# Two experts run densely over all tokens, the others in gathered blocks

**Profile.** One profiled execution on the slowest core, in us unless ns is written; L12 is line 12 of the kernel. 1 busy time (PEld: TensorE's weight loads), 2 busy tenths in 40 slices (PEclk: granted clock), 3 DMA queues, 4 the chain that ended last, 5 costly groups with the idle time before them and its releaser, 6 DMA issues.

```text
span 147.5 us, 3136 instructions
## 1 busy us (share of the span) xinstructions
PE 139.9 (95%) x995; PEld 110.2 (75%) x996; DVE 91.4 (62%) x236; ACT 71.2 (48%) x138; POOL 52.2 (35%) x67
## 2 busy tenths in 40 slices
PE   6769999999898999999999999999999999999991
PEld 7648676776575878888898877888878888678771
DVE  2756556345899969999872645653234322499993
ACT  3563184365744646046697665566655666200000
POOL 7806211000000020004742767667575576560000
PEclk9999999999999999999999999999999999999999
DMA  4999999999994999930772265867788999976954
GB/s 144 283 319 304 401 364 414 408 389 414 416 410 173 268 392 356 395 142 0 181 223 96 89 204 181 309 229 228 282 268 276 276 373 365 324 290 225 374 212 142
DMA packets 16912, 41.09 MB, mean 279 GB/s; under 512 B 2465, under 2 KB 2721, under 8 KB 16769
## 3 DMA queue, kind: packets, MB, share of 16 engines
q1 hardware_dynamic: 10336, 21.23, 41.1%
q0 software_dynamic: 3776, 12.59, 25.6%
q10 hardware_dynamic: 2784, 7.08, 12.4%
HBM read 31.98 MB, written 8.91 MB: 277 GB/s over the span
## 4 chain that ended last, share of the span: by engine, by line
PE 66%; DMA 12%; DVE 9%; issue 5%; ACT 4%; POOL 1%; SPq 1%; DVEq 0%; POOLq 0%
PE bank L1060 23%; PE bank L1269 20%; PE bank L1280 9%; PE bank L1254 5%; DMA xT_raw<-in_xT 4%; DMA y_rows<-y_ring,slot_row 4%; DMA low_sb<-y_rows 4%; PE bank L1127 2%; PE bank L1137 2%; DVE x_sb L1021 1%; DVE xt_ring L760 1%; PE bank L1146 1%; ACT xT_h L512 1%; DVE x_sb L1027 1%; DVE xT_l L729 1%
## 5 line engine op out<-in xcount | busy, mean ns | idle before, releaser
L1269 PE MATMUL bank<-xgT_sb,w_now 128*128 128x128 f32 x288 | 35.2, 275 | 0.1
L1269 PEld LDWEIGHTS bank<-xgT_sb,w_now 128*128 128x128 f32 x288 | 33.6, 192 | 0.8 <-issue 0.8
L471 POOL DMA_INDIRECT xg_sb<-xt_rows,slot_tok x22 | 21.6, 984 | 20.5 <-DVE slot_tok L897 12.7
L477 POOL DMA_INDIRECT y_rows<-y_ring,slot_row x18 | 19.5, 1083 | 15.5 <-DVE y_ring L954 14.9
L946 DVE SCALAR_TENSOR_TENSOR hT_sb<-bank,b_now,glT_sb 128x128 f32<-128x128 f32 x18 | 6.3, 350 | 24.2 <-ACT glT_sb L639 22.6
L629 ACT COPY w_now<-w_sb 128x1024 f32 x18 | 18.9, 1048 | 1.8 <-DVEq L911 1.8
L621 ACT COPY xgT_sb<-bank 128x512 f32<-128x512 f32 x18 | 10.5, 585 | 17.9 <-PE bank L1254 17.0
L1280 PE MATMUL bank<-w_sb,hT_sb 128*128 x36 | 18.3, 595 | 0.0
L954 DVE COPY y_ring<-bank 128x512 f32<-128x512 f32 x18 | 12.4, 691 | 6.9 <-PE bank L1280 6.8
L1254 PEld LDWEIGHTS bank<-ident,xg_sb 128*128 128x128 f32 x72 | 8.9, 141 | 8.1 <-issue 7.9
L1060 PE MATMUL bank<-xtT_h,sw_h 128*128 128x512 f32 x32 | 13.2, 412 | 0.1
(11 more groups left out here) (188 smaller groups left out, 244.4 us busy)
## 6 DMA issues: line engine op xcount, KB each, us to landing
w_sb<-in_w SPq DMA_DIRECT2D x8, 1024.0 KB, 9.7
w_sb<-in_w ACTq DMA_DIRECT2D x2, 2048.0 KB, 14.1
low_sb<-y_rows SPq DMA_DIRECT2D x8, 512.0 KB, 6.3
xt_rows<-xt_ring SPq DMA_DIRECT2D x8, 256.0 KB, 5.3
x_sb<-in_x SPq DMA_DIRECT2D x8, 256.0 KB, 3.3
out<-x_sb ACTq DMA_DIRECT2D x7, 256.0 KB, 3.8
xT_raw<-in_xT SPq DMA_DIRECT2D x3, 512.0 KB, 7.6
sw_raw<-in_sw SPq DMA_DIRECT2D x1, 1024.0 KB, 6.3
```

What stands on the lines that cost most here:

```text
L471: pool.indirect_dma_start(xg_sb[:, b % 4, :], None, xt_rows, bass.IndirectOffsetOnAxis(ap=slot_tok[:, b:b + 1], axis=0)).then_inc(gathered ...
L477: pool.indirect_dma_start(y_rows, bass.IndirectOffsetOnAxis(ap=slot_row[:, b:b + 1], axis=0), y_place(b), None).then_inc(y_scattered[b % Y ...
L1269: mm = pe.matmul(half[:, 0:P], w12_now[:, s % 2, (2 * k + m) * INTER:(2 * k + m + 1) * INTER], xgT_sb[:, s % 2, k, :], start=(k == 0), sto ...
```

**Starting point.**

| what | value |
|---|---|
| median of three runs | 149.55 us (148.89 to 149.57) |
| span of the profiled execution | 147.5 us |
| TensorE busy | 139.9 us (95%) |
| VectorE busy | 91.4 us (62%) |
| ScalarE busy | 71.2 us (48%) |
| GpSimd busy | 52.2 us (35%) |
| HBM read, written | 31.98 MB, 8.91 MB |
| products of the blocks' up part, line 1269 | 35.2 us busy, 288 records |
| the blocks' down part, line 1280 | 18.3 us busy, 36 records |
| the blocks' transposes, line 1254 | 10.8 us busy, 72 records |

**Task.**

```python
logits = xt @ router_w + router_b
scores = softmax(logits) + router_bias              # 16 experts
# the two best of four groups are kept, and in them the two best experts of each token
gate = zeros((T, 16)).at[arange(T)[:, None], idx].add(vals)
def step(y, p):
    w1, b1, w2, b2, w3, b3, ge = p                  # 512x128, 512x128, 128x512
    h = silu(xt @ w1 + b1) * (xt @ w2 + b2)
    return (y + ge[:, None] * (h @ w3 + b3), None)
y, _ = lax.scan(step, zeros_like(xt), (ew1, eb1, ew2, eb2, ew3, eb3, gate.T))
z = silu(xt @ sw1 + sb1) * (xt @ sw2 + sb2) @ sw3 + sb3   # shared expert, inner width 256
return x + (y + z)
```

**Change tried.** The two experts with most rows are found on the chip (`key`, `dense_e`). Their up parts run over all tokens as four more units of the shared expert's form, the hidden values are multiplied by the token's gate (`gated`, zero where the expert isn't chosen; the row of gates is spread over the partitions by a product with `row_pick`), and their down parts are two more chunks of the shared down part. The rows of these two experts get no slot. The others keep the gathered path: four blocks stand in straight code, and more, if there are any, in a loop of one block at a time. Weights are loaded by use, by the number of the expert. `y_rows` is set to zero first, since most of its rows are now never written, and all its rows come back in one piece after the last scatter.

```diff
+DENSE = 2
+STATIC = 4
+SHARED_UNITS = IC * HALVES_T
+UNITS = SHARED_UNITS + DENSE * HALVES_T
 # SyncE
-                    load_experts(sp, E // 2 + i - 1, E // 2 + i + 1, w12_sb, w12)
-            load_experts(sp, 0, E, w3_sb, w3)
+            sp.wait_ge(dense_known, 1)
+            dense = [sp.value_load(dense_e[0:1, j:j + 1], min_val=0, max_val=E - 1) for j in range(DENSE)]
+            for j in range(DENSE):
+                load_one(w12e_raw[:, j, :], w12, dense[j], w12e_in[j])
...
+            for s in range(STATIC):
+                e = sp.value_load(eid[0:1, s:s + 1], min_val=0, max_val=E - 1)
+                load_one(w12_ring[:, s, :], w12, e, w12_in[s])
+                load_one(w3_ring[:, s, :], w3, e, w3_in[s])
+            sp.wait_ge(all_stored, 1)
             for n in range(TILES // 2):
+                for k in range(K):
+                    sp.dma_start(rows_sb[:, k, 2 * n:2 * n + 2, :], by_tile[k][:, 2 * n:2 * n + 2]).then_inc(rows_in[n], 16)
 # GpSimd
+            for b in range(STATIC):
+                gather(b, b, gathered[b])
...
+            with pool.If(used > STATIC):
+                for b in range(STATIC, BLOCKS):
+                    with pool.If(used > b):
+                        n = b - STATIC + 1
+                        pool.wait_ge(xg_turned, STATIC)
+                        gather(b, 0, more_gathered)
+                        pool.wait_ge(more_copied, n)
+                        scatter(b, 0, more_stored)
+                        pool.wait_ge(more_stored, 16 * n)
 # ScalarE
-                    load_experts(act, 0, E // 2, w12_sb, w12)
+                    act.wait_ge(zeros_set, 1)
+                    for k in range(K):
+                        act.dma_start(y_rows[k * T:(k + 1) * T, :].rearrange("(i p) d -> p i d", p=P),
+                                      zeros[:].unsqueeze(1).to_broadcast([P, TILES, DIM])).then_inc(rows_zeroed, 16)
-                act.copy(w12_now[:, s % 2, :], w12_sb[:, bass.ds(e * W12, W12)]).then_inc(w12_ready, 1)
 # VectorE
+            then(dve.scalar_tensor_tensor(out=key[:], in0=counts, scalar=float(E), in1=cols[:, 0:E], op0=ALU.mult, op1=ALU.add))
+            then(dve.max(key_top[:], key[:]))
...
+            def gated(v):
+                dve.wait_ge(gate_row_done, v + 1)
+                dve.wait_ge(sh_hidden, SHARED_UNITS + v + 1)
+                part = unit_part(hid_sb, SHARED_UNITS + v)
+                dve.tensor_tensor(part, part, row_bank(v)[:], ALU.mult).then_inc(unit_gated, 1)
 # TensorE
+            def dense_up(u, m, first=0, last=KC):
+                n, c = unit_of(u)
+                for k in range(first, last):
+                    inner = slice((2 * k + m) * INTER, (2 * k + m + 1) * INTER)
+                    mm = product(unit_bank(u, m)[:], [part[:, c - IC, inner] for part in w12e_split],
+                                 [part[:, k, :] for part in xtT_split[n]], start=(k == 0), stop=(k == KC - 1))
+            def gate_row(v):
+                j, n = v // HALVES_T, v % HALVES_T
+                pe.matmul(row_bank(v)[:], row_pick[:, j, :], gateT[:, n * HALF:(n + 1) * HALF], start=True, stop=True
+                          ).then_inc(gate_row_done, 1)
+            dense_up(4, 0)
+            dense_up(4, 1)
...
+            dense_up(5, 0)
...
+            gate_row(0)
+            gate_row(1)
+            dense_up(5, 1, 0, KC // 2)
+            turn_xg(0)
+            dense_up(5, 1, KC // 2, KC)
...
+            up(0)
+            turn_xg(2)
+            up(1)
...
+            down(3)
+            more_blocks(pe, used, one)
...
+            dense_up(6, 0)
+            gate_row(2)
+            dense_up(6, 1)
+            gate_row(3)
+            dense_up(7, 0)
+            dense_up(7, 1)
+            def down_all(i, out, cols):
+                for c in range(IC + 1):
+                    down_part(out, i, c, cols, start=(c == 0), stop=False)
+                pe.matmul(out, gateT[:, i * P:(i + 1) * P], b3s_split[:, cols], start=False, stop=False)
+                pe.wait_ge(hs_done, UNITS - 1 + i * P // HALF)
+                down_part(out, i, IC + 1, cols, start=False, stop=True).then_inc(shared_done, 1)
-                    mm = pe.matmul(shared_bank(i)[:], diag[:, n, :], low_tiles(first, i), start=False, stop=True)
```

More of the change, by code:

```diff
@@ L29 @@
 TOP = 8
-BLOCKS = (K * T + E * (P - 1)) // P
-FULL = K * T // P
+DENSE = 2
+REST = K * T * (E - DENSE) // E
+BLOCKS = (REST + (E - DENSE) * (P - 1)) // P
 BPAD = 32
+STATIC = 4
+USED_AT = BPAD
+FAR = 1 << 13
 W12 = KC * 2 * INTER
@@ L35 @@
 HALF = T // 2
+HALVES_T = T // HALF
+SHARED_UNITS = IC * HALVES_T
+UNITS = SHARED_UNITS + DENSE * HALVES_T
 XCHUNKS = GROUPS_L + 1
 WARM_UP = 10
-LOW_ON_PE = (5, 6)
 HALVES = (slice(0, DIM // 2), slice(DIM // 2, DIM))
 STACK = 96
-BIG = 3.0e38
-UNROLL = 4
-AHEAD = UNROLL + 2
 XT_RING = 4
-EXPERTS_PER_LOAD = 4
 ARENA_KIB = 180
[L47 to L58, removed]
+assert K <= LIM and 2 * PAIRS == TILES and P == 1 << 7 and TILES == 2 * GROUPS_L
+assert STATIC < BLOCKS < BPAD and BPAD * P <= FAR and E & (E - 1) == 0
 def program(nc, x, xT, seq_slot, condWT, cond_b, lora, router_w, router_b, router_bias,
@@ L193, in program @@
         eid_f = sb("eid_f", [1, BPAD])
-        top_f = sb("top_f", [1, 1])
         nused = sb("nused", [1, 1], I32)
[L196 to L206, removed]
+        eid = sb("eid", [1, BPAD + 1], I32)
+        key = sb("key", [P, E])
+        key_top = sb("key_top", [P, TOP])
+        key_top_i = sb("key_top_i", [P, DENSE], I32)
+        dense_e = sb("dense_e", [P, DENSE], I32)
+        keep = sb("keep", [P, E])
+        far = sb("far", [P, E])
+        base_far = sb("base_far", [P, E])
+        row_no = sb("row_no", [P, 1], I32)
         rank = lgs
@@ L226, in program @@
         xT_in = [sem(f"xT_in{c}") for c in range(XCHUNKS)]
-        sw12_in, experts_in = sem("sw12_in"), sem("experts_in")
+        sw12_in = sem("sw12_in")
+        w12e_in = [sem(f"w12e_in{j}") for j in range(DENSE)]
+        w3e_in = sem("w3e_in")
+        w12_in = [sem(f"w12_in{s}") for s in range(STATIC)]
+        w3_in = [sem(f"w3_in{s}") for s in range(STATIC)]
         lora_in = [sem(f"lora_in{g}") for g in range(GROUPS_L)]
@@ L271, in xt_place @@
             return xt_ring[i % XT_RING // 2][:, i % 2, :]
[L273 to L278, removed]
         def sums(i):
@@ L293, in up_bank, with sum_bank, blocks_used, more_blocks @@
             return bank[(7, 4)[s % 2]]
[L295 to L332, removed]
+        def sum_bank(i):
+            return bank[(5, 6, 0, 1, 2, 3, 7, 4)[i]]
+        hid_sb = (hsT_sb, heT_sb)
+        hid_hi, hid_lo = (hsT_split[0], heT_split[0]), (hsT_split[1], heT_split[1])
+        def blocks_used(eng):
+            return eng.value_load(eid[0:1, USED_AT:USED_AT + 1], min_val=0, max_val=BLOCKS)
+        def more_blocks(eng, used, one):
+            with eng.If(used > STATIC):
+                with eng.Fori(STATIC, BLOCKS, 1) as b:
+                    with eng.If(b < used):
+                        one(b)
         def xT_chunk(c):
@@ L387, in _, with load_one @@
[L387 to L391, removed]
+            sp.wait_ge(cond_done, TILES)
+            sp.dma_start(x_sb[:], x.rearrange("(i p) d -> p i d", p=P)).then_inc(x_in, 16)
+            def load_one(to, frm, e, landed):
+                sp.dma_start(to, frm[bass.ds(e, 1)].rearrange("e p c -> p (e c)")).then_inc(landed, 16)
@@ new lines, in _ @@
+            sp.wait_ge(dense_known, 1)
+            dense = [sp.value_load(dense_e[0:1, j:j + 1], min_val=0, max_val=E - 1) for j in range(DENSE)]
+            for j in range(DENSE):
+                load_one(w12e_raw[:, j, :], w12, dense[j], w12e_in[j])
+            sp.wait_ge(rows_zeroed, 16 * K)
+            for j in range(DENSE):
+                load_one(w3e_raw[:, j, :], w3, dense[j], w3e_in)
+            sp.wait_ge(eid_ready, 1)
+            for s in range(STATIC):
+                e = sp.value_load(eid[0:1, s:s + 1], min_val=0, max_val=E - 1)
+                load_one(w12_ring[:, s, :], w12, e, w12_in[s])
+                load_one(w3_ring[:, s, :], w3, e, w3_in[s])
@@ L480, in group, with gather @@
[L480 to L483, removed]
-                    scatter(b)
-            for b in range(AHEAD):
-                gather(b)
+            def gather(b, s, landed):
+                pool.indirect_dma_start(xg_sb[:, s, :], None, xt_rows,
+                                        bass.IndirectOffsetOnAxis(ap=slot_tok[:, b:b + 1], axis=0)).then_inc(landed, 16)
@@ L488, in _, with scatter @@
+            def scatter(b, s, landed):
+                pool.indirect_dma_start(y_rows, bass.IndirectOffsetOnAxis(ap=slot_row[:, b:b + 1], axis=0),
+                                        y_ring[:, s, :], None).then_inc(landed, 16)
+            for b in range(STATIC):
+                gather(b, b, gathered[b])
             pool.wait_ge(slot_row_ready, 1)
             pool.wait_ge(eid_ready, 1)
-            top = last_group(pool)
```

(313 more changed lines are left out.)

326 lines of the change are left out of this document (117 added, 209 removed).

**Predicted.** The prediction took TensorE to bound the kernel wherever the change acts and counted its instructions: 149.55 - 43.3 - 0.9 + 34.3 + 2 = 141.6 us, range 138.5 to 146.

**Effect.**

| | before | after |
|---|---|---|
| median of six runs | 149.52 us (148.89 to 149.63) | 136.97 us (136.36 to 137.38) |
| span of the profiled execution | 147.5 us | 134.6 us |
| TensorE busy | 139.9 us | 128.7 us |
| ScalarE busy, GpSimd busy | 71.2, 52.2 us | 49.3, 21.0 us |
| HBM read | 31.98 MB | 19.40 MB |

What follows compares the result with a forecast made beforehand.

Steps and rivals of the forecast that it cites:

- 14 of the 18 gathered blocks go, at 3.09 us each, 43.3 us: In the loop over gathered blocks, TensorE loses 14 of 18 blocks at 3.09 us each, 43.3 us less.
- The dense work for two experts adds 34.3 us: On TensorE, two dense experts add up products 22.3 us, down products 11.1 us and gate rows 0.9 us: 34.3 us.
- The two diagonal products that VectorE's additions replace, 0.9 us: In the down part, VectorE's running addition replaces two diagonal products on TensorE, about 0.9 us less.
- 2 us added for hand-offs between the engines: Around dense units and four blocks, ScalarE and VectorE making gated high and low parts, with few blocks hiding chains, costs 2 us.
- The rows come back off the path: Near the end, the load of the rows, 5.24 us a piece, moves behind two dense units and off the path.
- The last 3.5 us stay: At the kernel's end, adding and storing keep their last 3.5 us.
- The slower way, more than four blocks: In the gathered path, each block beyond four runs alone in about 16 us; one gives some 157 us; slower 0.11.

**Why the prediction was right in its direction and missed the range.**

The main cause of the result: TensorE sets the time of both kernels, and the same work takes 11.63 us less of it. From the counting of rows to the last product TensorE is busy for 86.42 of 86.57 us before and for 74.93 of 74.94 us after, at full clock. The other 0.9 us of the 12.55 us between the medians are shorter stores at the end (0.37 us) and differences between executions. The prediction counted TensorE's instructions too, but came to 141.6 us with a range of 138.5 to 146; 136.97 us were measured. Its steps:

- *14 of the 18 gathered blocks go, at 3.09 us each, 43.3 us: right.* The four that are left take the same 0.44 us of transposes, 1.79 us of up products and 0.86 us of the down product.
- *The dense work for two experts adds 34.3 us: right, by 0.3 us too much.* One split product (one of the three fp32r products that stand for one fp32 product) measured 0.229 us, not 0.232; 142 of 512 columns and 12 of half width (0.12 us) make 34.0 us.
- *The two diagonal products that VectorE's additions replace, 0.9 us: too small by half.* An fp32 product of 512 columns takes 0.86 us on TensorE, and there were two: 1.7 us. The 0.9 us that was taken off is the price of one.
- *2 us added for hand-offs between the engines: this is the step that failed.* No hand-off cost TensorE anything in the kernel after, which is idle for 0.01 us in this stretch. The dense units ahead of the blocks cover the gathers and weight loads, and in the four blocks no product waits. After the last dense unit VectorE and ScalarE need from 108.06 to 110.98 us to make its gated high and low parts, but only token tiles 4 to 7 use them, and their first product with them comes at 122.2 us. What there was of the kind lies in the kernel before: a pause of 0.15 us ahead of its first block, for which the profile shows no releaser, and 0.23 us more for that block's up products. The kernel after has neither, so the term was 0.4 us of gain and not 2 us of cost.
- *The rows come back off the path: right.* They are gone from the chain that ended last. *The last 3.5 us stay:* after the last product 2.97 us became 2.60.
- *The slower way, more than four blocks: did not occur.* Four gathers and four scatters ran.

Counted with these prices, the products make 43.3 + 1.7 - 34.0 = 11.0 us of the 11.63. The start of the first block is 0.4 us of the remaining 0.6; the last 0.2 us were not found. The 2 us, the 0.8 us of the diagonal products, the 0.3 us of the dense work, the 0.6 us remainder and the 0.4 us of stores are 4.1 of the 4.6 us between 141.6 and 137.0 us.

What in the change earns this was measured part by part. With plain fp32 products for the two dense experts, all else as in the kernel after, the time was 145.58 us: 8.6 us of the 12.55 hang on the split form, three passes in 0.688 us in place of one fp32 product in 0.86 us. From the counting of rows to the last product that kernel took 83.2 us, 3.4 us less than the kernel before, and of these 1.7 us are the diagonal products and 0.4 us the start of the first block. The dense form in the blocks' own number format is only about 1.0 us cheaper than the 14 blocks, 42.3 against 43.3 us.

The blocks' up products, as they are laid out (the expert's weights loaded, 128 rows streamed), could not have taken the split form in place: with three fp32r products of 128 columns for each of them the kernel before took 169.85 to 173.23 us, since such a product costs 0.110 us, nearly half of one of 512 columns, and two records of the fp32 form cost no more than 0.112 us each. Weight loads were busy for 50.3 of 52.4 us of it, so the reading that fits is that 128 columns pay for a load that 512 columns hide. The blocks' down products were left in fp32 in that run. They have 512 columns already, so three fp32r products in 0.688 us for one in 0.86 would give an estimated 3.1 us in 18 blocks, before the work of making the low parts. That was not tried, nor were up products with the rows loaded and the weights streamed. And with only the weights of the six experts in use loaded, 24.11 in place of 31.98 MB read, the kernel before took 149.28 us beside 149.11: the loads had been hidden.

The Trainium skill bears on two of these points. "FP8 and Floating Point Precision", section "TensorE Precision Notes", states that true fp32 makes four passes through the array; the trace agrees for wide products, 0.86 us against 0.229 us for one fp32r pass, a factor of 3.8. "TensorE: Matmul & The Clock Gate", section "LDWEIGHTS (loading the stationary operand)", gives the load of P columns as about P / 1.2 ns, an estimate of 107 ns for 128 columns; the 0.110 us per narrow product agree.

The end is now nearly balanced: with the down part of one dense expert left out, the last addition came 5.5 us earlier, the time fell by 4.35 us to 132.62 us, and the chain that ended last ran through VectorE's additions.

All of this holds for inputs in which two experts hold 14 of the 18 blocks. No run shows inputs that are spread more evenly, where the loop for more than four blocks would run.

**What to carry to other kernels.**

Where one engine is busy all the time at full clock, count its instructions by their distance in a steady stretch, and add nothing for hand-offs before a row shows one: here that guess was the largest error. A gather that saves rows can lose to the dense form when it cuts the columns of a product so far that a cheaper number format no longer pays: here the dense form by itself was worth about 1 us, and the format that it allowed some 8 us. Price both forms from rows before you choose. Traffic and engines that are hidden behind the bound one give nothing back when they go.

**What the runs showed of the hardware.**

An fp32r pass with its weight load costs 0.110 us with 128 columns, about 0.12 with 256 and 0.229 with 512, so from 256 to 128 columns almost nothing is saved. The fp32 form of a product of 128 columns shows as two records at 0.112 us each, 0.224 us in all, and three narrow fp32r passes take 0.33 us. At 512 columns it is the other way round: 0.86 us for the fp32 product, 0.688 us for the three passes.

In the kernel before with three narrow fp32r products in place of each fp32 up product, TensorE paused for 2.62 us at the end of the loop, and its granted clock behind the pause was lower. The stretches are the pause, the next block, and the two down products after it:

```profile
141.31:143.93 2.62, 0.00 (x1) 0.04 (x1) 0.69 (x1) 0.00 (x0) 0.99 (x1) 1.00 0.72 182
143.93:147.47 3.54, 3.54 (x25) 3.54 (x26) 0.00 (x0) 0.95 (x3) 0.00 (x0) 0.78 0.43 163
147.47:150.23 2.76, 2.76 (x6) 1.25 (x6) 1.04 (x2) 0.00 (x0) 0.00 (x0) 0.66 0.50 165
150.23:153.00 2.77, 2.77 (x13) 2.26 (x13) 2.74 (x5) 0.00 (x0) 2.28 (x2) 1.00 0.36 129
```

The means of 0.78 and 0.66 lie between the two levels of 1.2 and 2.4 GHz, so part of each stretch ran at the lower one: an up part took 3.54 in place of 2.63 us, two down products 2.76 in place of 1.8 us. What the engine waited for in the pause was not found; the profile shows no releaser for it.
